# An adaLN block on one core: another order of the beginning, and a shift of its own for each kind of step

**Profile.** How to read it: one execution, slowest core, us unless ns; L and a number is a source line. 1 busy time by engine, 2 the same in 40 slices (tenths; PEclk the granted TensorE clock), 3 DMA queues, 4 the chain that set the end, 5 groups by cost and what they waited for, 6 DMA issues and landing times.

```text
span 622.3 us, 11358 instructions
## 1 busy us (share of the span) xinstructions
PE 541.1 (87%) x3888; PEld 409.3 (66%) x3888; DVE 410.2 (66%) x1296; ACT 308.6 (50%) x930; POOL 228.3 (37%) x465
## 2 busy tenths in 40 slices
PE   2466797999889989899998998999899999999995
PEld 2342365776657766666776665777576878788773
DVE  3758878664598787749876784867967455354433
ACT  1204996356475457657747765675655121212110
POOL 7201550144343441525334053344224153443442
PEclk9995599899899989899999997999999999999998
DMA  9397205111200052120005211100000000000000
GB/s 230 100 327 192 64 3 131 48 52 27 52 2 19 2 149 64 45 53 19 3 26 128 73 31 32 40 2 3 1 18 3 0 1 18 0 18 1 18 0 18
DMA packets 29770, 31.32 MB, mean 50 GB/s; under 512 B 6033, under 2 KB 25361, under 8 KB 29713
## 3 DMA queue, kind: packets, MB, share of 16 engines
q1 hardware_dynamic: 28752, 28.56, 16.7%
q0 software_dynamic: 960, 2.03, 1.1%
HBM read 21.87 MB, written 8.39 MB: 49 GB/s over the span
## 4 chain that ended last, share of the span: by engine, by line
PE 50%; DVE 19%; ACT 14%; issue 5%; SPq 4%; POOL 4%; DMA 3%; POOLq 0%; DVEq 0%; ACTq 0%
PE ps L1133 10%; PE ps L1146 8%; ACT ps L657 7%; PE ps L1166 6%; PE ps L1062 5%; DVE ps L842 4%; ACT prob L679 4%; SPq L440 4%; PE ps L1158 3%; PE ps L1159 2%; DVE act L919 2%; PE ps L1106 2%; DVE sil L915 2%; PE ps L1041 2%; DVE prob L850 1%
## 5 line engine op out<-in xcount | busy, mean ns | idle before, releaser
L657 ACT ACTIVATE ps<-ps,shift 128x256 f32<-128x256 f32 (+3 forms) x256 | 129.5, 522 | 49.3 <-DVE shift L842 48.7
L842 DVE CUSTOM_DVE_ANT_0 ps<-ps,masks 128x256 f32<-128x256 f32 (+3 forms) x256 | 118.8, 517 | 33.9 <-PE ps L1022 17.0
L679 ACT ACTIVATE prob<-ps 128x512 f32<-128x512 f32 x160 | 86.5, 626 | 32.6 <-PE ps L1041 32.5
L915 DVE SCALAR_TENSOR_TENSOR sil<-sil,ps 128x256 f32<-128x256 f32 (+1 forms) x96 | 40.2, 418 | 73.7 <-ACT sil L728 41.0
L1133 PE MATMUL ps<-h2T,w 128*128 128x256 f32 x352 | 86.3, 388 | 1.7 <-DVE qk_r L813 1.5
L1146 PE MATMUL ps<-um,b 128*128 128x256 f32 x320 | 84.0, 390 | 1.9 <-DVE act L919 1.4
L608 POOL TENSOR_TENSOR gsum<-act,pickWT 128x256 f32<-128x256 f32 (+1 forms) x48 | 37.7, 785 | 101.1 <-DVE act L919 101.0
L1133 PEld LDWEIGHTS ps<-h2T,w 128*128 128x128 f32 x352 | 66.7, 195 | 11.8 <-DVE qk_r L813 2.0
L1020 PE MATMUL ps<-KA,QA 102*128 102x256 bf16 (+1 forms) x256 | 52.3, 283 | 21.1 <-DMA KA<-qk_scratch 11.8
L601 POOL TENSOR_TENSOR gw<-act,pickWT 128x256 f32<-128x256 f32 (+1 forms) x48 | 35.5, 739 | 90.8 <-DVE act L919 88.5
L1041 PE MATMUL ps<-QA,KA 105*128 105x256 bf16 (+1 forms) x384 | 66.2, 263 | 3.0 <-ACT ps L657 1.2
(11 more groups left out here) (150 smaller groups left out, 935.4 us busy)
## 6 DMA issues: line engine op xcount, KB each, us to landing
qk_scratch<-qk_p SPq DMA_DIRECT2D x32, 192.0 KB, 2.5
QA<-qk_scratch SPq DMA_DIRECT2D x96, 64.0 KB, 2.3
KA<-qk_scratch SPq DMA_DIRECT2D x16, 192.0 KB, 3.0
KA<-qk_scratch SPq DMA_DIRECT2D x16, 128.0 KB, 2.9
result<-xs SPq DMA_DIRECT2D x8, 256.0 KB, 2.2
xs<-in_x SPq DMA_DIRECT2D x1, 1536.0 KB, 7.0
w<-in_w13T SPq DMA_DIRECT2D x1, 1408.0 KB, 11.8
prob<-in_wmod POOLq DMA_DIRECT2D x1, 1024.0 KB, 5.7
```

Source lines behind the costliest of these rows:

```text
L657: last = activation(scores, scores, ACT.Exp, scale=-1.0, bias=shift[:, s % 2, h, blk % 2:blk % 2 + 1], accum_out=zsum[:, s % 2, h, blk % 2 ...
L679: activation(prob_of(s, g)[:, at * 512:(at + 1) * 512], bank_of("p2", s, i), ACT.Exp).then_inc(sem["p2_exp"], 1)
L842: last = nc.vector.tensor_tensor_reduce(out=scores, in0=scores, in1=qmask[:, S - wide:S], scale=-1.0, scalar=3.3e38, op0=ALU.add, op1=ALU. ...
L915: linked(stt(out=sil[m0:m0 + m, slot, :], in0=sil[0:m, slot, :], scalar=1.0, in1=hidden[0:m, 0:HS], op0=ALU.add, op1=ALU.mult))
```

**Timings so far.**

| | us |
|---|---|
| time, median of 3 (lowest to highest) | 623.9 (619.49 to 625.24) |
| profiled execution | 624.16 |
| its span | 622.3 |
| TensorE busy (PE) | 541.1 (87%) |
| weight loads of TensorE (PEld) | 409.3 (66%) |
| VectorE busy (DVE) | 410.2 (66%) |
| ScalarE busy (ACT) | 308.6 (50%) |
| GpSimd busy (POOL) | 228.3 (37%) |

**Computes.**

```python
mod = (_silu(c) @ wmod).reshape(B, 6, 1, -1)          # sa, ca, ga, sb, cb, gb
h = _layernorm(x) * (1 + ca) + sa
q, k, v = split(h @ in_proj.T + in_proj_bias)         # 16 heads of 16
scores = q @ k.T * SCALE + (pos_k - pos_q) * slopes   # causal mask: -inf above the diagonal
attn = maximum(softmax(scores), 1e-10)
x = x + ga * ((attn @ v) @ out_w.T + out_b)
h = _layernorm(x) * (1 + cb) + sb
# for each of 8 experts, weighted by the routing (two of 8 per row are not zero):
h1 = h @ w1.T + h @ A1.T @ B1.T * 2;  h3 = h @ w3.T + h @ A3.T @ B3.T * 2
act = silu(h1) * h3
out += we * (act @ w2.T + act @ A2.T @ B2.T * 2)
x = x + gb * out
```

**Patch.** LN1 of the first two blocks of rows comes ahead of the slopes in the planner's order, and LN1 of the rest is cut into three parts of four blocks. The slope rows of QA and KA are loaded from GpSimd's queue instead of SyncE's. The loads of the second part of `wmod`, of `wo`, of the feed-forward weights and of the rest of x, which were issued in the beginning, wait for regroupings of the first two stages. The K rows of stage 0 are read back from ScalarE's queue, with semaphores of their own. Aims: `FIRST`, `PACE_A`, `PACE_F` and the lead of the QKV steps change; every kind of step gets a shift added to its aim; some costs that the planner uses change; `base` may run three tiles ahead of `g1` instead of two. Not shown below are the waits renamed to match and the count of rows landed.

```diff
@@ -36,7 +37,7 @@
         lag = {"pe": 0.25, "act": 0.1, "dve": 0.1, "pool": 0.12, "sp": 2.0}[engine] if lag is None else lag
-        self.steps[name] = (engine, cost, aim, [a for a in after if isinstance(a, tuple)], take, gives, lag)
+        self.steps[name] = (engine, cost, aim + self.shift.get(kind, 0), [a for a in after if isinstance(a, tuple)], take, gives, lag)
...
@@ -138,6 +139,7 @@
     NTURN = 3
+    LN1_BLOCKS = ((0, 2), (2, 2), (4, 4), (8, 4), (12, 4))
...
@@ -166,42 +172,45 @@
-        FIRST, PACE_A, FIRST_F, PACE_F = 32.0, (9.0, 25.0), 72.0, 9.6
-        t = Timetable(8)
+        FIRST, PACE_A, FIRST_F, PACE_F, AHEAD = 25.6, (10.0, 25.2), 72.0, 9.72, 24.0
+        SHIFT = dict(g0=-4, down_t=11, share=2, p2=-4, h1T=8, down_o=12, lse=2, hi=-8, xhat2=-1, max=-1, pickT=4, h2=-3, lora0=1, u=4, lcopy=-4, log=2, v=4, v_sb=4, x1=-1, pick=-1)
+        t = Timetable(8, SHIFT)
         step = t.step
-        t.arrivals = {("in", n): at for n, at in dict(x=5.0, x2=12.0, x_rest=24.0, wqkv=10.0, wmod=9.0, wmod_rest=22.0, rows=18.0,
-                                                      wo=24.0, ffn=48.0).items()}
+        t.arrivals = {("in", n): at for n, at in dict(x=4.5, slope=9.5, x2=8.5, wqkv=11.5, wmod=7.0, rows=20.0).items()}
...
         step("dve", "modt", 0, cost=0.4, aim=1, after=[("mod", 0)], gives=("mod", 0))
-        step("pe", "mod", 1, cost=3.6, aim=FIRST - 1, after=[("in", "wmod_rest")], take=True)
-        step("dve", "modt", 1, cost=0.4, aim=FIRST, after=[("mod", 1)], gives=("mod", 1))
-        step("pe", "grow", cost=1.8, aim=FIRST - 1, after=[("in", "wmod_rest")], take=True)
-        step("dve", "grows", cost=1.4, aim=FIRST, after=[("grow",)], gives=("grow",))
-        step("dve", "slopes", cost=3.2, aim=12)
-        step("sp", "slope_rows", cost=1.0, aim=14, after=[("slopes",)], lag=4.0)
-        for n in range(3):
-            step("sp", "load", n, cost=(0.6, 1.6, 2.5)[n], aim=(26, 30, 36)[n], after=[("in", "x2")])
+        step("pe", "mod", 1, cost=3.6, aim=FIRST + 4, after=[("load", 0)], take=True)
+        step("dve", "modt", 1, cost=0.4, aim=FIRST + 5, after=[("mod", 1)], gives=("mod", 1))
+        step("pe", "grow", cost=1.8, aim=FIRST + 4, after=[("load", 0)], take=True)
+        step("dve", "grows", cost=2.4, aim=FIRST + 5, after=[("grow",)], gives=("grow",))
+        step("dve", "slopes", cost=3.2, aim=12, after=[("in", "slope")])
+        step("pool", "slope_rows", cost=8.0, aim=14, after=[("slopes",)], lag=3.0)
+
+        step("pool", "load", 0, cost=1.0, aim=FIRST, after=[("regroup", 0, 0)], lag=4.0)
+        step("sp", "load", 1, cost=1.5, aim=FIRST, after=[("regroup", 0, 1)], lag=6.0)
+        step("pool", "load", 2, cost=4.5, aim=FIRST + 1, after=[("load", 0)], lag=4.0)
+        step("sp", "load", 3, cost=4.0, aim=FIRST + 12, after=[("regroup", 1, 1)], lag=10.0)
+        step("sp", "load", 4, cost=0.6, aim=FIRST + 20, after=[("load", 3)], lag=7.0)
...
             step("act", "gates", b, cost=0.5, aim=FIRST + 9 + b, after=[("gwide", b)], gives=("gwide", b))
-        for n in range(3):
-            blocks = (2, 2, 12)[n]
-            aim = (0, 14, FIRST + 14)[n]
-            step("dve", "stat", n, cost=0.4 * blocks + 0.8, aim=aim, after=[("in", ("x", "x2", "x_rest")[n])])
+        for n, (first, many) in enumerate(LN1_BLOCKS):
+            aim = (0, 14)[n] if n < 2 else start[4 * (n - 1)] - 38
+            step("dve", "stat", n, cost=0.4 * many + 0.7, aim=aim, after=[("in", ("x", "x2")[n]) if n < 2 else ("load", 4)])
             step("act", "seed1", n, cost=0.15, aim=aim, after=[("stat", n)])
-            step("dve", "rstd1", n, cost=1.8, aim=aim, after=[("seed1", n)])
+            step("dve", "rstd1", n, cost=1.7, aim=aim, after=[("seed1", n)])
...
-            ahead = start[2 * s] - (28 if s else 30)
+            ahead = start[2 * s] - AHEAD
...
                 ahead = start[0] - 12
-            step("dve", "xhat1", s, cost=0.65, aim=ahead, after=[("rstd1", min(s, 2)), s and ("h1T", s - 1)])
+            step("dve", "xhat1", s, cost=0.65, aim=ahead, after=[("rstd1", s if s < 2 else b + 1), s and ("h1T", s - 1)])
...
@@ -210,7 +219,9 @@
                 step("sp", "write", s, n, cost=1.1, aim=ahead + n, after=[("split", s, n), s > 1 and ("regroup", s - 2, n)], lag=5.0)
-                step("sp", "regroup", s, n, cost=3.3, aim=ahead + n, after=[("write", s, n), s > 1 and ("p2", s - 2, N2[u] * (n + 1) // 2 - 1)], lag=4.0)
+                if s == 0:
+                    step("act", "regroup_k", n, cost=1.5, aim=ahead + n, after=[("write", s, n)], lag=3.0)
+                step("sp", "regroup", s, n, cost=3.2 if s == 0 else 4.2, aim=ahead + n, after=[("write", s, n), s > 1 and ("p2", s - 2, N2[u] * (n + 1) // 2 - 1)], lag=4.0)
...
@@ -227,10 +238,10 @@
                     i += k * half1
-                    step("pe", "p1", s, i, cost=0.22 if u else 0.25, aim=aim, after=[("regroup", s, k), s or ("slope_rows",), s or ("in", "rows")], take=True)
-                    cost = 0.615 if u else (0.7 if i % 3 < 2 else 1.0)
+                    step("pe", "p1", s, i, cost=0.23 if u and i % 2 == 0 or not u and i % 3 < 2 else 0.18 if u else 0.24, aim=aim, after=[("regroup", s, k), s or ("slope_rows",), s or ("in", "rows"), s or ("regroup_k", k)], take=True)
+                    cost = (0.615, 0.48)[i % 2] if u else (0.7 if i % 3 < 2 else 1.0)
                     step("dve", "max", s, i, cost=cost, aim=aim, after=[("p1", s, i)])
-                    cost = 0.66 if u else (0.9 if i % 3 < 2 else 1.36)
+                    cost = (0.66, 0.555)[i % 2] if u else (0.9 if i % 3 < 2 else 1.36)
...
@@ -243,7 +254,7 @@
                     g = i // G2[u]
-                    step("pe", "p2", s, i, cost=0.43 if u and i % 7 < 4 else 0.5, aim=aim, after=[("lrow", s, k), NG * s + g > 1 and ("pv", *divmod(NG * s + g - 2, NG))], take=True)
+                    step("pe", "p2", s, i, cost=(0.24 if u and i % 7 < 4 else 0.34 if i % G2[u] < G2[u] - 1 else 0.46), aim=aim, after=[("lrow", s, k), NG * s + g > 1 and ("pv", *divmod(NG * s + g - 2, NG))], take=True)
...
@@ -279,7 +290,7 @@
                 full = f < NF
-                step("pe", "base", n, cost=1.72 if full else 0.86, aim=aim, after=[("h2", s), n > 1 and ("g1", n - 2)], take=True)
+                step("pe", "base", n, cost=1.72 if full else 0.86, aim=aim, after=[("h2", s), n or ("load", 3), n > 2 and ("g1", n - 3)], take=True)
...
@@ -432,6 +443,11 @@
+        def rows_of_keys(queue, s, n, landed):
+            for row, many in K_RUNS:
+                queue.dma_start(KA[row * DH:(row + many) * DH, keys_of(s // 2, s % 2), n * HK:(n + 1) * HK, :],
+                                scratch[KT + n, s % 2, 0:many].rearrange("c (d h) q -> (c d) h q", d=DH)).then_inc(sem[f"{landed}_{n}"], 16)
+
...
@@ -456,32 +472,26 @@
             for kind, *key in order["sp"]:
-                if kind == "slope_rows":
-                    sp.wait_ge(sem["slope_wide"], 6)
-                    for i in range(3):
-                        for n in range(2):
-                            load(QA[R_SLOPE + i:R_SLOPE + i + 1, n, :, :], slope_w[:, i, :], "slopes_in")
-                        for n in range(3):
-                            load(KA[R_POS + i:R_POS + i + 1, n, :, :], slope_w[:, 3 + i, :], "slopes_in")
-                elif kind == "load":
-                    n, = key
-                    if n == 0:
-                        load(xs[:, NB:, :], xv[:, NB:, :], "x_rest_in")
-                    elif n == 1:
+                if kind == "load":
+                    n, = key
+                    if n == 1:
+                        sp.wait_ge(sem["rows_landed_0"], rows_landed(0))
+                        load(a13[:], a13T.rearrange("(k p) n -> p k n", p=P), "u_in")
                         load(b13[:], b13T, "ffn_in")
-                        load(a13[:], a13T.rearrange("(k p) n -> p k n", p=P), "ffn_in")
+                    elif n == 3:
+                        sp.wait_ge(sem["zero_done"], 5)
                         load(w13[:], w13T.rearrange("(k p) n -> p k n", p=P), "ffn_in")
-                    else:
-                        sp.wait_ge(sem["zero_done"], 3)
...
                         load(b2[:], b2T, "ffn_in")
+                    else:
+                        load(xs[:, NB:, :], xv[:, NB:, :], "x_rest_in")
...
                     need("qk_split", 2 * s + n + 1)
-                    need(f"rows_landed_{n}", ROWS_LANDED * (s - 1))
+                    need(f"rows_landed_{n}", rows_landed(s - 2))
...
@@ -494,9 +504,8 @@
                                          scratch[n, s % 2, part].rearrange("(d h) q -> d h q", d=DH)).then_inc(sem[f"rows_landed_{n}"], 16)
-                    for row, many in K_RUNS:
-                        sp.dma_start(KA[row * DH:(row + many) * DH, keys_of(s // 2, s % 2), heads, :],
-                                     scratch[KT + n, s % 2, 0:many].rearrange("c (d h) q -> (c d) h q", d=DH)).then_inc(sem[f"rows_landed_{n}"], 16)
```

(70 more changed lines are left out.)

**Effect.** Faster: a run takes 8.3% less time than it did.

The kernel now takes 571.6 us (median of 4, 569.8 to 573.2) against 624.3 us before: a ratio of 0.917, with a 95% interval of 0.911 to 0.923. The span of the profiled execution fell from 622.3 to 569.1 us, by 53.2 us.

A forecast was written before the change was run, and what follows sets the result against it. TensorE was taken to set the time, except in the beginning, a queue of small delays. About 20 us gained there, about 4 and some 3 given back, 0 for shifted aims: net about 14 of 623.9, so 610 us, range 598 to 620.

The forecast's parts named there:

- the shifted aims: Stretch with little idle time behind the beginning: reordered steps were given 0, plus or minus 6 us.
- 20 us sooner for the first scores: Beginning: four gains together bring the first score matmul from 52.79 us to near 33 us.
- some 7 us given back: Behind the earlier start: about 4 us of modulation matmuls and some 3 us of postponed weights are lost again.
- the modulation matmuls: TensorE: matmuls that move behind the scores give back about 4 us.
- 3 us of postponed weights: SyncE's queue: postponed weights standing ahead of the rows of the normalizer give back some 3 us.
- LN1 ahead of the slopes: VectorE's beginning: with LN1 first, xhat comes near 11 us instead of 21.20, 10 us gained.
- the wait of the write for SyncE: Beginning: split Q and K, ready at 33.4 us, are written at 38.51 by busy SyncE; 5 us gained.
- the landing of the write: Beginning: 7.3 us from write to first regrouping behind large loads, usually 2.5 us; 3 to 4 us gained.
- the regrouping: Beginning, from 45.78 to 52.79 us: K on ScalarE's queue saves about 1 us.
- the 5.94 us of slope broadcasts: Beginning: VectorE broadcasts the slopes for 5.94 us before it starts LN1, so xhat comes at 21.20 us.
- The rival that was named: Postponed loads delay second pass and FFN by all 20 us gained, new order adds 10 us waits: 634 us; slower 0.08.

**Why the prediction was wrong.**

**The main cause of the outcome was valued at zero.** The kernel became 52.7 us faster (624.3 to 571.6 us), and most of it is the order that the planner makes of the steps behind the beginning: that order alone, with the old beginning, took 589.6 us against 624.7, which is 35.1 us. On top of the new beginning the same order is worth 43.8 us (615.4 to 571.6). The prediction gave the shifted aims "0, plus or minus 6 us", since they reorder steps "in a stretch that already has little idle time", and gave the new costs, paces and lead no term at all. That term of its sum is the step that failed, and it failed in the row on which it rested. The little idle time was read from 500 to 550 us, where TensorE is busy for 48.91 of 50 us, but that is feed-forward work alone. The new order acts mostly between 100 and 450 us, where attention and feed-forward work are mixed, and there the kernel before left TensorE idle for 32.6 of 350 us at a mean clock of 0.97; after, it is 13.4 us at 1.00, while with the new beginning alone it stayed at 32.5 us and 0.97.

**What the order changes.** TensorE runs its steps in a fixed order, so a step that is not ready holds up all that stand behind it. Before, units of the first score pass stood one behind the other and waited for PSUM banks from ScalarE (4.5 us from 100 to 450 us), the transposes of the normalizer waited for GpSimd (4.5 us) and the down projections for VectorE (3.6 us). After, the first is no longer in the list, which goes down to 0.2 us (the same matmuls wait 1.9 us for VectorE instead), the second is 1.4 us and the third 0.5 us. The two halves of the change show whose doing that is: with the new beginning alone the three are 3.9, 2.4 and 5.1 us; with the new order alone 0.5 and 1.3 us, and for the down projections 1.1 us in the whole span. Taking the shifts of the two down projections out again brought their wait for VectorE from 1.5 back to 7.6 us in the span, and the time to 588.9 us. The Trainium skill ("Perfetto Trace Analysis", section "Optimization Strategy") says that interleaving regimes may help when the most-contended engine changes over time. Both kernels interleave, and the runs agree that it matters how: 35.1 us for another order alone.

**Shifts and costs work together.** The change without the shifts took 597.4 us, and with the planner's old costs 597.5 us: each time 3.9% is lost of the 6.9% that the new order gives on top of the new beginning. The shifts are not all of it: without them the kernel is still 18 us faster than with the new beginning alone. Aims and costs enter the same plan, and neither kept even half of that gain without the other; why, step by step, was not traced.

**The clock was left out.** The same 3888 matmuls were busy for 541.1 us before and 522.8 after. Four low-rank matmuls take 1.03 us at full clock and 1.92 us behind a stretch of waits; from 220 to 230 us the granted clock was 0.83 with TensorE busy for 7.20 us. From 100 to 550 us the kernel after has a clock of 1.00 in every 50 us, where the kernel before has 0.93 to 0.97 in five of the seven up to 450. The Trainium skill ("TensorE: Matmul & The Clock Gate", section "What's actually happening") says that "the default state is throttled, and activity releases the throttle"; the trace agrees, so that a wait of TensorE can cost more than its own length. But the sum of idle time does not set the clock: with the shifts taken out, the same 350 us had 26.6 us of it and a clock of 1.00, and with the new order alone 18.8 us and 0.98. Nor is the clock all of the smaller busy time: with the new order alone the matmuls were busy for 14.4 us less than before (526.7 us), while the mean clock of the span only rose from 0.950 to 0.956, which over 588 us is an estimated 4 us. The rest was not traced. How the interior's gain divides between idle time and clock was thus not isolated; the traces have 20.1 us less idle and 15.6 us less busy behind the first scores.

**The beginning was right in its main steps.** Forecast were 20 us sooner for the first scores (33 us) and some 7 us given back, net about 14 (the terms as they stand give 13). With the new beginning alone, the first scores came at 33.2 us, 19.6 us sooner, and the kernel ended 9.4 us sooner. So what is given back was mis-sized: 10 us instead of 7. Of this, the modulation matmuls stand for 7.1 us, which they took among the scores; the prediction had put about 4 us, and before the change they took 3.7 us. Among the scores they ran at half the clock (0.50 from 33 to 48 us). The other term, 3 us of postponed weights ahead of the normalizer's rows, did not come that way: SyncE issued the rows of the first octet at 55.7 us and the weights only behind them, to 61.5, and the next rows followed at 68.7. The one wait of the second pass for such rows, 2.5 us, came at 86.7 us; whether it is the remaining 3 us was not traced. With the new order in place, the beginning is worth more: 17 us by the ratios (0.945 with the order alone, 0.917 with both). By term, in the kernel after: xhat 12.1 us sooner (forecast 10, for LN1 ahead of the slopes alone); the wait of the write for SyncE 5.1 us (5); the landing of the write 3.8 us (3 to 4); the regrouping 1.8 us longer (forecast 1 shorter), the last Q rows of the first octet taking 6.2 us to land while those of the second octet and the K rows were under way; and 1.6 us lost between xhat and the split, where the modulation's copy out of PSUM waited behind the slopes on VectorE. The forecast took the 5.94 us of slope broadcasts for work of VectorE. In both traces with the old beginning one of the six is stretched (to 4.92 us before, to 4.28 us with the new order alone), beside GpSimd's memsets; with the memsets moved ahead all six take 1.29 us. So 4.65 us of what stood ahead of LN1, and ahead of SyncE's slope rows, would by this estimate have gone without LN1 first; no run separates the two.

**The rival that was named did not come.** The postponed loads were to hold up the second pass and the FFN by all that the start gained, and the new order was to open 10 us of waits. In the kernel after the second pass began 12.9 us sooner (63.01 instead of 75.95 us), the first stage was stored 13.1 us sooner, and TensorE idled 20.1 us less behind the first scores.

**What to carry to other kernels.**

Read the idle time of the engine that sets the time in each stretch that a change acts on, and not in the one where it is busiest: a new order of a stretch with 9% of idle time was worth more here (35.1 us alone) than the whole new beginning (9.4 us alone). Where engines run a fixed order, ask for each wait of that engine which ready work stands behind it; moving steps by a few us in the plan removes such waits, with the work unchanged. Aims and costs of a planned order belong together: taking either back lost more than half of what the order had given.

**What the runs showed of the hardware.**

The half clock of TensorE came back in the middle of a kernel in which it was 87% busy, after five waits in a row of which the longest was 1.43 us (granted clock 0.50 in each us from 226 to 229). In the kernel after it is gone from 100 to 550 us, with 4% of TensorE's time idle from 100 to 450 us instead of 9%. The share of idle time does not decide it: at 7.6% in the run without the shifts the mean clock there was 1.00 too, and at 5.4% in the run with the new order alone 0.98.

One step of VectorE beside GpSimd's memsets was stretched in each kernel until these ended: a broadcast of 0.27 us took 4.92 us (11.21 to 16.13 us of the kernel before, the memsets from 11.99 to 15.99), and a step of 0.17 us took 1.74 us (4.49 to 6.23 us of the kernel after, the memsets from 2.22 to 6.25). That it is the memsets was not tested by a run, and other steps beside them, the statistics of LN1 from 3.42 to 4.18 us of the kernel after, kept theirs (0.41 us each).

DMAs issued while many others are under way land late: the 64 KB rows of Q took 6.3 us as the median from 20 to 60 us of the kernel after (the DMA engines were 99% busy from 26 to 35 us), and 2.4 us over its whole span.
